# Projection, output, up and down products as four matmuls of 32 weight columns side by side

## The chip, the cores and the metric

The kernel runs on one core of a Trainium2 chip. The metric is the device time of one execution in microseconds (us). Engines: PE is TensorE (PEld its weight loads), DVE is VectorE, ACT is ScalarE, POOL is GpSimd, SP is SyncE, which issues most DMAs.

## The reference

One block of a gated cross-attention layer in float32, B = 4 batches of S = 1024 tokens, width D = 512, 16 heads of 32, feed-forward width 2048:

```
x = x + tanh(g_xattn) * (softmax(Q K^T / sqrt(32), masked) V Wo^T + bo)
        Q = layernorm(x) Wq^T + bq;  K, V = ctx Wk^T + bk, ctx Wv^T + bv
x = x + tanh(g_ffn) * qlinear(gelu(qlinear(layernorm(x), W1, b1)), W2, b2)
qlinear(x, W, b): x and W rounded to 8-bit integers by one scale each,
        integer product, times both scales, + b
```

## The kernel before

It has five stages, one behind the other, each in a block of its own that ends with all engines waiting for one another: `stage_project`, `stage_attend`, `stage_output`, `stage_up`, `stage_down`. Each engine's program is written out by hand, and semaphores tie them together.

`stage_project` goes through eight chunks of 512 tokens, two in each pass of a loop of four passes (`pe.Fori(0, B)`). A chunk has 12 products (four of K, four of V, four of Q), each 128 rows of output by 512 columns. A product is 12 matmuls in one PSUM bank: four pieces of the contraction by three parts (high times high, high times low, low times high of float16 pairs). Among the V products stand the transposes of the normalized x (`turn`, 128x128 float32, 16 a chunk in four lots: two lots behind the first V product, one behind the second and one behind the third). ScalarE takes products and transposes out of PSUM, VectorE splits them in high and low.

`stage_attend` computes scores, maxima, exponentials and their product with V, straight code for 16 groups of four heads. All its matmuls already have 32 weight columns, four of them side by side, each at its own quarter of the array (`tile_position=(0, c)`) and of the output's partitions:

```
for c in range(0, P, DK):
    last = nc.tensor.matmul(ring[slot][c:c + DK, j], qs[buf][:, h, q * P + c:q * P + c + DK],
                            ks[buf][:, h, j * HALF:(j + 1) * HALF], tile_position=(0, c), start=True, stop=True)
```

`stage_output` multiplies by Wo: eight chunks, two a pass of a loop, four products of 12 matmuls each. `stage_up` has 64 units (eight matmuls each, two PSUM banks), straight code, with four bfloat16 transposes of 128x128 (`("T", i)`) behind every second unit until all 32 token tiles are turned (24 of them stand among the units, 8 ahead). ScalarE makes the GELU, SP stores it, VectorE takes its extrema over four units at a time. `stage_down` loads the GELU, VectorE and ScalarE round it, PE multiplies: eight chunks of 64 matmuls, straight code.

In the profile, a matmul of projection is on L259, one of output on L944, of up on L1146, of down on L1355; the transposes are on L266 and L1138.

Of the kernel before, what the change touches and what calls it, by code (L numbers as in the profile page):

```python
# [29 lines left out]
P = 128  # L30
B, S, D, H, DK, F = 4, 1024, 512, 16, 32, 2048
TOK = B * S
DC = D // P
FC = F // P
HALF = 512
GH = P // DK
# [14 lines left out]
def hold(eng, semaphore, value, passed):  # L51

    eng.wait_ge(semaphore, value)
    eng.sem_inc(passed, 1)


def ffn_piece(d, b, s):
# [4 lines left out]
def stage_project(nc, d, k):  # L62

    with ExitStack() as ctx:
# [28 lines left out]
        RING = 6  # L93
        pj = [ctx.enter_context(nc.psum_tensor(f"proj{i}", [P, HALF], F32)) for i in range(RING)]
# [153 lines left out]
        @block.tensor  # L248
        def _(pe):
            pe.sem_inc(projected, 2 * OUT)  # L250
            pe.sem_inc(turned, 2 * DC)

            def product(n, j, lh, ll, rh, rl):


                pe.wait_ge(evacuated, OUT * n + j + 1 + OUT - RING)
                for c in range(DC):
                    for part, (a, w) in enumerate(((lh, rh), (lh, rl), (ll, rh))):
                        last = nc.tensor.matmul(pj[j % RING][:], a(c), w(c), start=(c == 0 and part == 0),  # L259
                                                stop=(c == DC - 1 and part == 2))  # L260
                last.then_inc(projected, 1)

            def turn(n, c):
                pe.wait_ge(xl_ready, DC * n + c + 1 + 2)
                for i in range(4):
                    last = nc.tensor.transpose(tp[c % 2][:, i * P:(i + 1) * P], xn[:, i, c * P:(c + 1) * P], k.id32[:])  # L266
                last.then_inc(turned, 1)

            pe.wait_ge(consts_done, 1)
            pe.wait_ge(lo_done, 1)  # L270
            with pe.Fori(0, B) as b:
                for s in range(2):
                    n = 2 * b + s
                    pe.wait_ge(cl_ready, n + 3)
                    for e in range(4):
                        sl = slice(e * P, e * P + P)
                        product(n, e, lambda c: k.wh[:, 0, c, sl], lambda c: k.wl[:, 0, c, sl],
                                lambda c: ch[:, s, c], lambda c: cl[:, s, c])
                    pe.wait_ge(lo_done, 2)
                    for t in range(4):  # L280
                        sl = slice(t * P, t * P + P)
                        product(n, 4 + t, lambda c: ch[:, s, c, sl], lambda c: cl[:, s, c, sl],
                                lambda c: k.wh[:, 1, c], lambda c: k.wl[:, 1, c])
                        if t == 0:
                            pe.wait_ge(xn_ready, 4 * (n + 3))
                            turn(n, 0)
                        if t < 3:
                            turn(n, t + 1)
                    pe.wait_ge(lo_done, 3)
                    pe.wait_ge(xl_ready, DC * (n + 2))  # L290
                    for e in range(4):
                        sl = slice(e * P, e * P + P)
                        product(n, 8 + e, lambda c: k.wh[:, 2, c, sl], lambda c: k.wl[:, 2, c, sl],
                                lambda c: xh[:, c], lambda c: xl[:, c])
# [574 lines left out]
def stage_output(nc, d, k):  # L869


    with ExitStack() as ctx:
# [5 lines left out]
        w = sb("ffn_w_in", [P, 2, F], F32)  # L878
# [5 lines left out]
        banks = [ctx.enter_context(nc.psum_tensor(f"out_proj{i}", [P, D], F32)) for i in range(8)]  # L884
# [9 lines left out]
        @block.sync  # L894
        def _(sp):
            def load_o(b, s):
                n = 2 * b + s
                cols = slice(s * HALF, (s + 1) * HALF)
                groups = lambda name: d[name].rearrange("(b g) p t -> b p g t", g=GH)[b]
                hold(sp, projected, 4 * (n + 1), sp_passed)  # L900
                sp.dma_start(oh[:, s], groups("OH")[:, :, cols]).then_inc(o_in[s], 16)
                sp.dma_start(ol[:, s], groups("OL")[:, :, cols]).then_inc(o_in[s], 16)


            for s in range(2):
                load_o(0, s)
            with sp.Fori(0, B - 1) as b:
                for s in range(2):
                    load_o(b + 1, s)
                    hold(sp, x2_ready, 4 * (2 * b + s + 3), sp_passed)  # L910
                    load_x(sp, d, k, b + 1, s, x_loaded[s])
# [20 lines left out]
        @block.tensor  # L932
        def _(pe):
            pe.sem_inc(projected, 8)
            with pe.Fori(0, B) as b:
                for s in range(2):
                    n = 2 * b + s
                    pe.wait_ge(o_in[s], 32 * (b + 1))
                    for t in range(4):
                        pe.wait_ge(x2_ready, 4 * n + t + 1)  # L940
                        for g in range(GH):
                            a, al = oh[:, s, g, t * P:(t + 1) * P], ol[:, s, g, t * P:(t + 1) * P]
                            for part, (l, r) in enumerate(((a, k.wh), (a, k.wl), (al, k.wh))):
                                last = nc.tensor.matmul(banks[4 * s + t][:], l, r[:, 3, g], start=(g == 0 and part == 0),  # L944
                                                        stop=(g == GH - 1 and part == 2))
                        last.then_inc(projected, 1)

        @block.scalar
# [78 lines left out]
def stage_up(nc, d, k):  # L1027


    with ExitStack() as ctx:  # L1030
# [8 lines left out]
        xqT = sb("xqT", [P, 2, DC, S], BF16)  # L1039
        g = sb("gelu", [P, NG, S], F32)  # L1040
        coef = sb("scale_shift", [P, 2, TILES], F32)
        par = Params(nc, ctx, "x")
        RING = 4
# [21 lines left out]
        @block.sync  # L1065
        def _(sp):
            for u in range(STORED):
                sp.wait_ge(gelu_done, u + 1)
                sp.dma_start(d["G"][u // FC][u % FC], gelu(u)).then_inc(stored[u % NG], 16)
            for i in range(NG):  # L1070
                sp.wait_ge(stored[i], 16 * STORED // NG)
# [52 lines left out]
        @block.tensor  # L1124
        def _(pe):
            par.across(nc, pe, k, turned, spread)
            for n, (kind, i) in enumerate(FLOW):
                if n >= RING:
                    before, j = FLOW[n - RING]
                    pe.wait_ge(copied if before == "T" else gelu_done, j + 1)  # L1130
                out = ring[n % RING]
                if kind == "T":
                    if i < PER:
                        pe.wait_ge(first_quantized, i + 1)
                    else:
                        pe.wait_ge(quantized, i - PER + 1)
                    for c in range(DC):
                        last = nc.tensor.transpose(out[:, 0].bitcast(BF16)[:, c * P:(c + 1) * P], xq[:, i % NQ, c * P:(c + 1) * P], k.idb[:])  # L1138
                    last.then_inc(xq_turned, 1)
                    continue  # L1140
                tc, m = divmod(i, FC)
                if m == 0:
                    pe.wait_ge(copied, PER * (tc + 1))
                for j in range(2):
                    for c in range(DC):
                        last = nc.tensor.matmul(out[:, j], k.w_int[:, 0, c * F + m * P:c * F + (m + 1) * P],  # L1146
                                                xqT[:, tc % 2, c, j * HALF:(j + 1) * HALF],
                                                start=(c == 0), stop=(c == DC - 1))
                last.then_inc(multiplied, 1)

        @block.scalar
# [86 lines left out]
def stage_down(nc, d, k):  # L1238

    with ExitStack() as ctx:  # L1240
# [7 lines left out]
        g = sb("g_in", [P, NG, Q, HALF], F32)  # L1248
        hq = sb("hq", [P, 2, FC, HALF], BF16)
        gs = sb("gate_scale", [P, 1], F32)  # L1250
        par = Params(nc, ctx, "h")
        banks = [ctx.enter_context(nc.psum_tensor(f"down{i}", [P, D], F32)) for i in range(8)]
# [91 lines left out]
        @block.tensor  # L1344
        def _(pe):
            par.across(nc, pe, k, turned, spread)
            for c in range(CH):
                for i in range(FC):
                    m = ORDER[NQ * c + i // Q][1] * Q + i % Q
                    if i % Q == 0:  # L1350
                        pe.wait_ge(quantized, NQ * c + i // Q + 1)
                    if i == 0 and c >= 2:
                        pe.wait_ge(y_ready, 4 * (c - 1))
                    for t in range(4):
                        last = nc.tensor.matmul(banks[4 * (c % 2) + t][:], hq[:, c % 2, m, t * P:(t + 1) * P],  # L1355
                                                k.w_int[:, 1, m * D:(m + 1) * D], start=(i == 0), stop=(i == FC - 1))
                last.then_inc(multiplied, 1)


# [74 lines left out]
```

## Time and profile before

| | us |
|---|---|
| median of 3 runs | 1582.28 (1577.43 to 1584.48) |
| profiled execution | 1579.47 |
| its span, first to last instruction | 1577.7 |
| PE busy | 1402.0 (89%), 14,575 matmuls |
| PEld busy | 579.6 (37%), 14,598 loads |
| DVE busy | 1291.7 (82%) |
| POOL busy | 930.1 (59%) |
| ACT busy | 868.2 (55%) |

A share of busy time is a mean over stages with different limits. A matmul's busy time overlaps that of the next one, since a new one starts before the last has left the array; what a stream costs is read from the distance of the starts.

### The profile page before, as it was taken

The numbers are of one execution on the slowest core, as the hardware profiler recorded it, in microseconds if no ns is written. First come the engines' busy times: TensorE is split into PE (matmuls) and PEld (weight loads), VectorE is DVE, ScalarE is ACT, GpSimd is POOL, SyncE is SP. The second block draws the span as 40 slices with busy tenths as digits, with TensorE's granted clock in tenths as the row PEclk, the third lists the DMA queues.
The fourth block names the chain that finished last, engine by engine and source line by source line (L and its number), as shares of the span: only waits on it lengthen the run. The fifth ranks groups of instructions, "written<-read, shape, count | busy, mean of one in ns | idle before, by whom it ended". The sixth has DMA issues, their size and how long they took to land. (4 is left out here: it accounts for less than half of the span.)

```text
span 1577.7 us, 34377 instructions
## 1 busy us (share of the span) xinstructions
PE 1402.0 (89%) x14575; PEld 579.6 (37%) x14598; DVE 1291.7 (82%) x1337; ACT 868.2 (55%) x932; POOL 930.1 (59%) x693
## 2 busy tenths in 40 slices
PE   3899999659999999999999999999969839893997
PEld 1344444313333333333333333333324314441443
DVE  7777776388888888888888888888529969999786
ACT  3233323216666666667766767666732458763453
POOL 7222111028888888888888888888936669900000
PEclk9899999889999999999999999999989959996999
DMA  9466555570332133312332133300038506653986
GB/s 293 114 225 214 181 179 192 135 203 9 85 81 66 35 85 88 79 38 65 86 82 62 39 85 82 85 22 13 21 120 277 202 27 255 249 217 113 335 291 220
DMA packets 126921, 207.06 MB, mean 131 GB/s; under 512 B 11956, under 2 KB 65204, under 8 KB 125248
## 3 DMA queue, kind: packets, MB, share of 16 engines
q1 hardware_dynamic: 119616, 187.73, 38.6%
q0 software_dynamic: 3424, 8.95, 1.8%
q10 hardware_dynamic: 3744, 8.39, 1.5%
q8 instruction: 105, 1.72, 0.5%
q14 instruction: 32, 0.26, 0.0%
HBM read 124.29 MB, written 72.35 MB: 125 GB/s over the span
## 5 line engine op out<-in xcount | busy, mean ns | idle before, releaser
L718 POOL TENSOR_TENSOR x<-x 128x512 f32<-128x512 f32 x512 | 673.6, 1328 | 141.3 <-ACT x L759 134.9
L786 DVE TENSOR_REDUCE row_max<-ring 128x1 f32<-128x1024 f32 x512 | 609.9, 1214 | 99.5 <-PE ring L620 97.5
L759 ACT ACTIVATE x<-ring 128x1024 f32<-128x1024 f32 x512 | 514.1, 1024 | 240.5 <-PE ring L682 239.5
L644 PE MATMUL o_acc<-x,v 128*32 128x512 f32 x2048 | 264.4, 592 | 3.2 <-ACT x L759 2.3
L682 PE MATMUL ring<-ffn_w_int 128*32 128x512 f16 x2560 | 194.2, 380 | 6.0 <-DVE row_max L786 6.0
L620 PE MATMUL ring<-ffn_w_int 128*32 128x512 f16 x2560 | 193.8, 379 | 6.1 <-DVE row_max L786 6.1
L620 PE MATMUL ring<-x 128*32 128x512 f16 x1536 | 119.2, 392 | 26.9 <-DMA v<-scratch_V 15.5
L653 PE MATMUL sum_acc<-x,ones 128*32 128x512 f32 x1024 | 132.1, 592 | 1.5 <-POOL x L718 1.5
L1146 PE MATMUL hid<-xqT,ffn_w_int 128*128 128x512 bf16 x499 | 119.6, 394 | 10.2 <-ACT xqT L1176 8.0
L1355 PE MATMUL down<-ffn_w_int,hq 128*128 128x512 bf16 x502 | 113.4, 383 | 15.2 <-ACT hq L1341 14.5
L682 PE MATMUL ring<-x 128*32 128x512 f16 x1536 | 115.4, 380 | 4.2 <-DVE row_max L786 4.1
L682 PEld LDWEIGHTS ring<-ffn_w_int 128*32 128x32 f16 x2560 | 63.1, 96 | 152.5 <-DVE row_max L786 83.2
L229 POOL CAST ctxT_hi<-x 128x2048 f16<-128x2048 f32 x7 | 13.6, 1944 | 168.6 <-PE proj L259 109.8
L1290 POOL DMA_DIRECT2D out<-x x7 | 8.8, 1263 | 170.9 <-DVE x L1316 170.9
L620 PEld LDWEIGHTS ring<-ffn_w_int 128*32 128x32 f16 x2560 | 66.5, 97 | 114.3 <-issue 31.5
L1341 ACT ACTIVATE hq<-g_in,minus_magic 128x2048 bf16<-128x2048 f32 x28 | 56.0, 2002 | 51.8 <-DVE g_in L1310 51.8
L1185 ACT ACTIVATE gelu<-hid,b_cols,x_par 128x1024 f32<-128x1024 f32 x56 | 66.0, 1206 | 29.3 <-PE hid L1146 20.6
L1355 PEld LDWEIGHTS down<-ffn_w_int,hq 128*128 128x128 bf16 x512 | 49.6, 98 | 78.5 <-ACT hq L1341 19.3
L644 PEld LDWEIGHTS o_acc<-x,v 128*32 128x32 f32 x2048 | 59.3, 110 | 51.9 <-ACT x L759 7.0
L1146 PEld LDWEIGHTS hid<-xqT,ffn_w_int 128*128 128x128 bf16 x512 | 50.3, 101 | 69.7 <-ACT xqT L1176 8.3
L620 PEld LDWEIGHTS ring<-x 128*32 128x32 f16 x1536 | 38.7, 98 | 97.2 <-DVE row_max L786 27.8
L682 PEld LDWEIGHTS ring<-x 128*32 128x32 f16 x1536 | 38.9, 96 | 92.6 <-DVE row_max L786 43.7
(181 smaller groups left out, 2063.9 us busy)
## 6 DMA issues: line engine op xcount, KB each, us to landing
scratch_G<-gelu SPq DMA_DIRECT2D x56, 512.0 KB, 2.6
g_in<-scratch_G SPq DMA_DIRECT2D x28, 1024.0 KB, 5.9
x<-in_ctxT SPq DMA_DIRECT2D x8, 1024.0 KB, 6.9
x<-in_x SPq DMA_DIRECT2D x8, 1024.0 KB, 8.8
scratch_V<-x SPq DMA_DIRECT2D x32, 256.0 KB, 3.1
v<-scratch_V SPq DMA_DIRECT2D x16, 512.0 KB, 8.5
out<-x POOLq DMA_DIRECT2D x7, 1024.0 KB, 7.3
ffn_w_int<-scratch_QH SPq DMA_DIRECT2D x20, 256.0 KB, 4.1
```

Source lines behind the costliest of these rows:

```text
L229: nc.gpsimd.tensor_copy(ch[:, s], c_in[:, s]).then_inc(ch_ready, 1)
L620: last = nc.tensor.matmul(ring[slot][c:c + DK, j], qs[buf][:, h, q * P + c:q * P + c + DK], ks[buf][:, h, j * HALF:(j + 1) * HALF], tile_p ...
L644: last = nc.tensor.matmul(oacc[h * DK:(h + 1) * DK], v[buf][:, kt, h * DK:(h + 1) * DK], prob[:, s % 2, h, part], tile_position=(0, h * DK ...
L653: last = nc.tensor.matmul(dacc[h * DK:(h + 1) * DK], k.ones[:], pair[:, s % 2, h], tile_position=(0, h * DK), start=(kp == 0), stop=(kp == ...
L682: last = nc.tensor.matmul(ring[slot][c:c + DK, j], ks[buf][:, h, kt * P + c:kt * P + c + DK], qs[buf][:, h, hf * HALF:(hf + 1) * HALF], ti ...
L718: nc.gpsimd.tensor_tensor(pair[:, s % 2, h], prob[:, s % 2, h, 0], prob[:, s % 2, h, 1], ALU.add).then_inc(pair_done, 1)
L759: nc.scalar.activation(prob[:, s % 2, h], ring[slot][:], ACT.Exp, scale=SM_SCALE).then_inc(exp_done, 1)
L786: nc.vector.tensor_reduce(mraw[:, i:i + 1], ring[slot][:], AX.XY, ALU.max).then_inc(max_done, 1)
L1146: last = nc.tensor.matmul(out[:, j], k.w_int[:, 0, c * F + m * P:c * F + (m + 1) * P], xqT[:, tc % 2, c, j * HALF:(j + 1) * HALF], start=( ...
L1185: nc.scalar.activation(gelu(i), src[:].rearrange("p j t -> p (j t)"), ACT.Gelu, bias=k.b1[:, i % FC:i % FC + 1], scale=par.both).then_inc( ...
L1341: nc.scalar.activation(hq[:, c % 2, q * Q:(q + 1) * Q], piece(i)[0], ACT.Identity, bias=k.minus_magic[:, 0:1]).then_inc(quantized, 1)
L1355: last = nc.tensor.matmul(banks[4 * (c % 2) + t][:], hq[:, c % 2, m, t * P:(t + 1) * P], k.w_int[:, 1, m * D:(m + 1) * D], start=(i == 0), ...
```

## The change

Each matmul of these four places becomes four, each with 32 of the 128 weight columns, at its own column position of the array and with its own quarter of the output's partitions. Rows, moving operand, order, PSUM banks and semaphores stay, and the transposes stay whole.

```diff
+def matmul_by_columns(nc, out, weights, moving, start, stop):
+
+    for c in range(0, P, DK):
+        last = nc.tensor.matmul(out[c:c + DK], weights[:, c:c + DK], moving, tile_position=(0, c), start=start, stop=stop)
+    return last
...
-                        last = nc.tensor.matmul(pj[j % RING][:], a(c), w(c), start=(c == 0 and part == 0),
-                                                stop=(c == DC - 1 and part == 2))
+                        last = matmul_by_columns(nc, pj[j % RING], a(c), w(c), c == 0 and part == 0, c == DC - 1 and part == 2)
...
-                                last = nc.tensor.matmul(banks[4 * s + t][:], l, r[:, 3, g], start=(g == 0 and part == 0),
-                                                        stop=(g == GH - 1 and part == 2))
+                                last = matmul_by_columns(nc, banks[4 * s + t], l, r[:, 3, g], g == 0 and part == 0, g == GH - 1 and part == 2)
...
-                        last = nc.tensor.matmul(out[:, j], k.w_int[:, 0, c * F + m * P:c * F + (m + 1) * P],
-                                                xqT[:, tc % 2, c, j * HALF:(j + 1) * HALF],
-                                                start=(c == 0), stop=(c == DC - 1))
+                        last = matmul_by_columns(nc, out[:, j], k.w_int[:, 0, c * F + m * P:c * F + (m + 1) * P],
+                                                 xqT[:, tc % 2, c, j * HALF:(j + 1) * HALF], c == 0, c == DC - 1)
...
-                        last = nc.tensor.matmul(banks[4 * (c % 2) + t][:], hq[:, c % 2, m, t * P:(t + 1) * P],
-                                                k.w_int[:, 1, m * D:(m + 1) * D], start=(i == 0), stop=(i == FC - 1))
+                        last = matmul_by_columns(nc, banks[4 * (c % 2) + t], hq[:, c % 2, m, t * P:(t + 1) * P],
+                                                 k.w_int[:, 1, m * D:(m + 1) * D], i == 0, i == FC - 1)
```

On PE in projection, at the end of the first V product of a chunk, before the change: products go to `proj`, transposes to `xn_turned`, and a transpose row stands for four matmuls.

```order
L259 MATMUL proj<-w_lo,ctxT_hi 128x512
L259 MATMUL proj<-w_hi,ctxT_lo 128x512
L285 REGISTER_ALU
L264 ISA
L266 MATMUL xn_turned<-identity_f,xn 128x128 x4
L264 REGISTER_ALU
L266 MATMUL xn_turned<-identity_f,xn 128x128 x4
L256 REGISTER_ALU
L259 MATMUL proj<-w_hi,ctxT_hi 128x512
```

The same place after the change.

```order
L60 MATMUL proj<-w_lo,ctxT_hi 32x512 x4
L60 MATMUL proj<-w_hi,ctxT_lo 32x512 x4
L291 REGISTER_ALU
L270 ISA
L272 MATMUL xn_turned<-identity_f,xn 128x128 x4
L270 REGISTER_ALU
L272 MATMUL xn_turned<-identity_f,xn 128x128 x4
L263 REGISTER_ALU
L60 MATMUL proj<-w_hi,ctxT_hi 32x512 x4
```

The order is the same, and the transposes with 128 columns now stand between matmuls with 32.

On PE in stage up, two units (16 matmuls to `hid`) and the transposes of a token tile behind them, before the change and then after it.

```order
L1146 MATMUL hid<-xqT,ffn_w_int 128x512 x16
L1138 MATMUL hid<-identity_bf,xq 128x128 x4
L1146 MATMUL hid<-xqT,ffn_w_int 128x512 x16
L1138 MATMUL hid<-identity_bf,xq 128x128 x4
L1146 MATMUL hid<-xqT,ffn_w_int 128x512 x16
```

```order
L60 MATMUL hid<-xqT,ffn_w_int 32x512 x64
L1143 MATMUL hid<-identity_bf,xq 128x128 x4
L60 MATMUL hid<-xqT,ffn_w_int 32x512 x64
L1143 MATMUL hid<-identity_bf,xq 128x128 x4
L60 MATMUL hid<-xqT,ffn_w_int 32x512 x64
```

Here too 64 matmuls take the place of 16 between the same transposes.

## Rows read from the trace of the kernel before

**Rows 1.** Busy time by stretch: length, PE, PEld, DVE, ACT, POOL, clock, DMA share, GB/s

```profile
24.90:303.00 278.10, 269.88 (x1280) 128.58 (x1280) 198.93 (x316) 85.39 (x138) 61.06 (x48) 0.98 0.56 179
303.00:1158.00 855.00, 803.72 (x11773) 303.20 (x11776) 725.40 (x701) 565.61 (x609) 682.59 (x514) 0.99 0.28 69
1165.00:1253.00 88.00, 82.05 (x373) 36.92 (x374) 72.61 (x99) 26.01 (x13) 49.24 (x13) 0.95 0.76 262
1284.00:1421.00 137.00, 121.29 (x595) 56.14 (x607) 123.98 (x35) 100.88 (x116) 94.33 (x76) 0.93 0.53 215
...
166.80:199.80 33.00, 32.95 (x161) 15.77 (x160) 23.95 (x40) 10.21 (x17) 7.35 (x5) 1.00 0.61 199
```

**Rows 2.** PE's waits in projection: us in total, times, longest

```profile
PE xn_turned L266 <- DVE xnT_lo L405: 8.0, 2, 7.7
```

**Rows 3.** Timeline of VectorE in stage up: start, us, what

```profile
1302.76 4.42 DVE L1121 TENSOR_REDUCE gelu_extrema<-gelu 128x1 f32<-128x4096 f32 x1 [12.91 <-ACT gelu L1185]
1307.09 4.41 DVE L1122 TENSOR_REDUCE gelu_extrema<-gelu 128x1 f32<-128x4096 f32 x1
1311.42 4.41 DVE L1121 TENSOR_REDUCE gelu_extrema<-gelu 128x1 f32<-128x4096 f32 x1
```

**Rows 4.** Timeline of PE in stage up

```profile
1305.22 3.62 PE L1146 MATMUL hid<-xqT,ffn_w_int 128*128 128x512 bf16 x16
1308.67 0.39 PE L1138 MATMUL hid<-identity_bf,xq 128*128 128x128 bf16 x4
1308.89 3.40 PE L1146 MATMUL hid<-xqT,ffn_w_int 128*128 128x512 bf16 x15
```

**Rows 5.** The chain that ended last, in stage down: start, us, what

```profile
1546.42 1.34 DVE g_in L1310
1547.79 2.01 ACT hq L1341
1549.82 5.58 DMA g_in<-scratch_G
...
1567.44 4.93 PE down L1355 x22
```

**Rows 6.** Timeline of PE in projection, two stretches

```profile
25.28 0.63 PE L259 MATMUL proj<-ctxT_lo,w_hi 128*128 128x512 f16 x1
25.70 0.63 PE L259 MATMUL proj<-ctxT_hi,w_lo 128*128 128x512 f16 x1
...
110.68 0.38 PE L259 MATMUL proj<-ctxT_hi,w_lo 128*128 128x512 f16 x1
110.89 0.38 PE L259 MATMUL proj<-ctxT_hi,w_hi 128*128 128x512 f16 x1
```

**Rows 7.** Timeline of PE in attention, its start and later

```profile
318.53 6.38 PE L620 MATMUL ring<-x 128*32 128x512 f16 x56 [15.45 <-DMA v<-scratch_V]
...
708.25 0.60 PE L682 MATMUL ring<-ffn_w_int 128*32 128x512 f16 x8
708.69 0.60 PE L620 MATMUL ring<-ffn_w_int 128*32 128x512 f16 x8
709.12 0.60 PE L682 MATMUL ring<-ffn_w_int 128*32 128x512 f16 x8
```

**Rows 8.** Timeline of PE and its weight loads around transposes in projection

```profile
150.39 1.04 PE L266 MATMUL xn_turned<-identity_f,xn 128*128 128x128 f32 x8
...
151.26 0.38 PE L259 MATMUL proj<-w_hi,ctxT_hi 128*128 128x512 f16 x1
151.27 0.10 PEld L259 LDWEIGHTS proj<-w_lo,ctxT_hi 128*128 128x128 f16 x1
...
153.64 0.38 PE L259 MATMUL proj<-w_hi,ctxT_lo 128*128 128x512 f16 x1
...
154.14 0.65 PE L266 MATMUL xn_turned<-identity_f,xn 128*128 128x128 f32 x4
```

**Rows 9.** Groups of transposes over the whole trace: busy, mean ns of one, idle before

```profile
L266 PE MATMUL xn_turned<-identity_f,xn 128*128 128x128 f32 x128 | 18.8, 280 | 8.2 <-DVE xnT_lo L405 8.0
L1138 PE MATMUL hid<-identity_bf,xq 128*128 128x128 bf16 x128 | 14.0, 240 | 12.7 <-DVE xq L1116 10.7 <-ACT xq L1161 1.4 <-ACT xqT L1176 0.6
```

**Rows 10.** Instruction queue (whole span, attention, projection), a landing, the loop's jump

```profile
q8 instruction: 105, 1.72, 0.5%
...
q8 instruction: 93, 1.52, 0.8%
...
q8 instruction: 2, 0.03, 0.0%
...
scratch_OH<-o_hi SPq DMA_DIRECT2D x32, 128.0 KB, 1.7
...
L271 PEldq COMPARE_BRANCH  x4: 76/210/230, 100.7 to 299.1; - x4
```

## Prediction

> **What bounds the kernel now.** I read the stretches first, to see in which stage TensorE sets the time [rows 1]. Projection (24.9 to 303 us) has PE busy for 269.9 of 278.1 us. The list of its waits holds one of weight, 7.7 us for `xnT_lo` in the first chunk [rows 2]; the rest of the 8.0 us is short. So what a product costs PE there, the program pays. Attention (303 to 1158) is not touched. The output product (1165 to 1253) has PE busy 82 of 88 us. In stage up (1284 to 1421) PE is busy 121 of 137 us, but VectorE has no gap from 1302.76 on: an extremum over four units takes two reductions that start 4.33 us apart, so four units cost it 8.66 us [rows 3], while PE needs 3.67 us for two units and a transpose, 7.34 for four [rows 4]. In stage down the chain that ended last goes through ScalarE, the loads of `g_in` and VectorE, with PE in it for the last products [rows 5].
>
> Next, what one product costs in either form. Whole form, 128 weight columns, 512 moving columns: starts 0.43 us apart while the clock is at its lower level, 0.21 to 0.22 us at the upper one (110.68, 110.89) [rows 6]; I use 0.216 (sixteen products and four transposes in 3.67 us, below). Column form, in attention: two groups of four matmuls start every 0.43 us at the upper level (708.25, 708.69, 709.12), 0.216 a group, and at the lower level 56 matmuls, 14 groups, take 6.38 us: 13 spacings and a last matmul of 0.6, so 0.44 a group [rows 7]. Group and whole matmul thus cost the same in a dense stream, and nothing in the change is gained by streaming.
>
> **The change part by part.** 1. *The stream.* 2,560 matmuls (1,152 projection, 384 output, 512 up, 512 down) become 10,240, with as many weight loads: 7,680 more of each. In a stream each group replaces a matmul at the same 0.216 us: 0. The cover is that four loads of 32 columns lie beside the group before them; attention shows that for runs of some three units, and on average an instruction every 855/23,549 = 36 ns [rows 1]. The new stream needs 8 in 0.216 us, 27 ns each, for tens of us. The cheap bound is 0; the dear one, if 36 ns were the engine's limit, is (8 x 0.036 - 0.216) = 0.07 us for each of the 1,536 groups of projection and output, 110 us. I take 0, because pieces of attention run at 27 ns without falling behind [rows 7].
>
> 2. *Alternation.* Transposes stay whole: four `xn` transposes in three places of each projection chunk (two lots, one, one), and the `xq` transposes of stage up. The array so changes between 128 columns at a time and four times 32, where before it never did inside a stage. No row of before shows such a change. Bound below: 0, if the array takes either form behind the other as it takes transposes behind products now (eight transposes from 150.39 to 151.26, 0.109 each) [rows 8]. Next bound: the matmul behind a change waits until the one before has ended. A product lasts 0.38 us and its successor starts after 0.216 [rows 6], so going in costs 0.16; an `xn` transpose lasts 0.280 and starts 0.109 apart [rows 8, 9], so coming out costs 0.17: 0.33 a place. Dear bound: the weight load, 0.10 us on each side [rows 8], isn't hidden either: 0.53. I take the middle, 0.43, since a load that is queued can go partly beside. Projection has 8 x 3 = 24 places, one of them ahead of the 7.7 us wait: 23 x 0.43 = 9.9 us. Chunks start their last lot late already, as at 154.14 (0.50 us behind the product of 153.64 instead of 0.216) [rows 8]; 0.28 us of slack in each of some four chunks absorbs as much: -1. So 9 us (bounds 0 and 11.5).
>
> The Trainium skill, "TensorEngine Tiling (Array Packing)", section Tiling Modes, says that changing the tiling mode drains TensorE. No run here shows it yet. By that rule alone the term is 23 x 0.33 = 7.6 us, by the rows as they stand anything from 0.
>
> In stage up there are 24 places between units. A place costs 0.38 - 0.216 plus 0.240 - 0.055 = 0.35 us [rows 4, 9], at most 0.55. PE's four units then need 7.34 + 2 x 0.55 = 8.4 us at most, still under VectorE's 8.66, which is the work that hides it. What shows is the one place ahead of VectorE's first reduction: 0.5 us. Without that cover it would be 24 x 0.43 = 10. Output and down have no whole matmuls among the products: 0.
>
> 3. *Code of the loops.* Projection is a loop of four passes. A pass is (1,280 matmuls and as many loads)/4 = 640 instructions. Attention's 23,549 PE instructions go with 93 packets of 16 KB on the instruction queue, one per 253 [rows 1, 10]; the projection's four passes have 2 such packets [rows 10], that is 640/253 = 2.5 fetched once, none in passes two to four, and PE's waits hold no other than those above [rows 2] although the jumps take the sequencer 0.2 us [rows 10]. After the change a pass has (1,152 + 32) x 2 = 2,368 instructions, 9.4 packets. If all of it is still kept, 0. If not, each of three jumps back waits for a fetch. The nearest rows for that are a packet's own time, 0.5% x 16 x 1577.7/105 = 1.2 us, and 1.7 us from issue to landing of a small transfer [rows 10]; with the engines 56% busy in this stage I take 2.0. The queue ahead hides some 0.3. So 3 x 1.7 = 5 us (bounds 0 and 3 x 2 = 6 for one wait per jump). I take 5, as a body 3.7 times as long as any shown to stay is likelier fetched anew than kept. Output's body grows from 192 to 768 instructions, 3.0 packets, near what is shown to be kept: 0. In up and down the code is straight, and a packet comes per 253 instructions, now each 6.8 us instead of 27: 0.
>
> The Trainium skill, "Runtime: NRT & Kernel Launch", section Instruction fetch mechanics, gives PE room for 2,048 instructions and says that a jump outside what is held stalls for a fetch; 2,368 would be over it, 640 was not, and the trace agrees as far as it goes.
>
> Sum: 0 + 9 + 0.5 + 5 = 14.5 us on the profiled execution's 1579.47: 1594. The median of the runs shown is 2.8 us above that execution, so 1596.8, and I say 1596.
>
> **The rivals.** A. *The change costs nothing measurable*: either form follows the other as freely as transposes follow products now, and only the fetch may show: 1582 to 1587. For it: equal spacings in both forms [rows 6, 7]. Against it: nothing in the trace has the two forms side by side. Chance 0.24, of which the 1587 half.
>
> B. *Alternation costs and the loop's code is kept*: 1582.3 + 9.5 = 1592. This is inside my forecast's range and counted with it.
>
> C. *Issue becomes the bound*: the sequencer can't send 8 instructions in 0.216 us for long, or each of the 9.4 packets of a pass waits. At 30 ns an instruction a group costs 0.24, 0.024 x 1,536 = 37 us: 1619; with 1.2 us for each of 4 x 9.4 packets 45 us: 1627. It decides as soon as an instruction takes over 27 ns. Against it: attention's dense pieces. Chance 0.10.
>
> D. *Faster*: four matmuls at once could hold the clock up, or raise it sooner, where whole ones leave it low. The rows show the granted clock at 0.98 in projection and 0.95 in output [rows 1]; the time lost at the lower level is (1 - 0.98) x 278 + 0.05 x 88 = 10 us. All of it back, and none of the costs above, gives 1572. Against it: column form at the start of attention ran at the lower level too (0.44 a group) [rows 7]. It needs over 8 of the 10 us to be 0.5% faster. Chance 0.05.
>
> **How the numbers follow.** Forecast with B: 0.61, from 1585 (half of 0.33 a place, the code kept) to 1601 (both dear bounds: 12 + 0.5 + 6). 0.5% of 1582 is 7.9 us, about what a measurement of this kernel tells from no change. The range over all cases: below 1582 lie D and the lower part of A, some 0.12; above 1612 half of C and what is dearer than my bounds, some 0.08. So 1582 to 1612. Slower: 0.61 x 0.87 + 0.10 = 0.63. Same: the rest of the forecast, 0.08, and A, 0.24: 0.32. Faster: 0.05.
>
> **What would show it.** Step 1: in projection, groups of four start 0.216 us apart between transposes, as the output product's do; a mean above is C. Step 2: from the last group ahead of `xn` transposes to the first transpose 0.38 us or more instead of 0.216, and likewise behind them, with a chunk 1.3 us longer than the 33.0 us of now [rows 1]; VectorE without gaps in up, and the stage no longer than 0.5 us more. Step 3: packets on the instruction queue in every pass (about 38 in projection instead of 2), and a gap of some 2 us in PE at three jumps. Wrong I would be if chunks stay at 33.0 us (A), if attention, output or down change, or if the gaps at the jumps are many us each.

## The result and the profile after

The changed kernel takes 1599.11 us (median of 4 runs, 1598.05 to 1601.51) against 1581.69 us of the kernel before (4 runs, 1577.43 to 1584.48): a ratio of 1.011, 95% interval 1.009 to 1.013, 17.4 us slower. Its profiled execution took 1599.56 us (span 1597.7), 20.1 more than that of before.

The stretches of the changed kernel, in the order of the first four of [rows 1], with columns as there:

```profile
28.20:322.00 293.80, 278.34 (x4736) 136.84 (x4736) 204.90 (x316) 87.16 (x139) 59.00 (x47) 0.98 0.53 168
337.00:1176.00 839.00, 803.96 (x11776) 302.56 (x11772) 728.72 (x699) 564.58 (x608) 681.48 (x514) 0.99 0.27 65
1188.00:1273.00 85.00, 84.39 (x1536) 40.74 (x1536) 75.19 (x101) 27.40 (x14) 51.38 (x14) 0.98 0.76 258
1291.00:1441.00 150.00, 131.24 (x2179) 64.68 (x2179) 134.76 (x58) 110.76 (x128) 99.19 (x80) 0.91 0.49 198
```

From the first product to the first matmul of attention it is 308.7 us (28.21 to 336.89) instead of 293.7 (24.88 to 318.53): 15.0 of the 20 us. From there to the output product -0.8, output and what follows it up to the first transpose of up +0.5, the rest to the end +2.0. The first product starts 3.3 us later. That is not the column form: of all 14 profiles of this document seven start at 28.2 us and seven at 24.7 to 25.0, and either group has kernels with and without column form in projection. In the first group VectorE's short write of the key rows begins 0.2 us behind the start of a memset of GpSimd, in the second 0.5 us ahead of it; what decides between the two isn't shown.

The 3.3 us of the start can't simply be set beside the 15.0, since in this pair the first chunk takes most of them back: PE waits there for VectorE, 5.5 us instead of 7.7. The last lot of transposes of the first chunk is a better point to count from. These rows show it, and the last product of projection, in the changed kernel and then before:

```profile
58.89 0.66 PE L272 MATMUL xn_turned<-identity_f,xn 128*128 128x128 f32 x4
...
321.19 0.39 PE L60 MATMUL proj<-xnT_hi,w_lo 128*32 128x512 f16 x4
```

```profile
58.07 0.62 PE L266 MATMUL xn_turned<-identity_f,xn 128*128 128x128 f32 x4
...
302.70 0.38 PE L259 MATMUL proj<-xnT_hi,w_lo 128*128 128x512 f16 x1
```

Up to this lot the changed kernel is 0.8 us late, and from it to the last product it takes 262.3 us instead of 244.6. So 17.7 of the 20 us lie in the rest of projection, which is what has to be explained.

VectorE at the start, of the changed kernel:

```profile
10.61 1.21 DVE L431 TENSOR_REDUCE any_kept<-q_f 4x1 f32<-4x1024 f32 x1
11.85 3.84 DVE L433 TENSOR_SCALAR x<-q_f,any_kept 4x1024 f16<-4x1024 f32 x1
```

The same operation of before took 1.03 us, from 11.33. PE's waits in projection, of the changed kernel, against [rows 2]:

```profile
PE xn_turned L272 <- DVE xnT_lo L411: 8.2, 4, 5.5
PE proj L60 <- issue: 6.8, 3, 2.5
```

"issue" is new: three times PE stood with nothing to wait for but its own sequencer. The timeline shows the first of them, and the jump on the sequencer beside it [rows 10]:

```profile
105.41 0.39 PE L60 MATMUL proj<-xnT_hi,w_hi 128*32 128x512 f16 x4
105.62 0.39 PE L60 MATMUL proj<-xnT_lo,w_hi 128*32 128x512 f16 x4
105.84 0.39 PE L60 MATMUL proj<-xnT_hi,w_lo 128*32 128x512 f16 x4
108.78 0.40 PE L60 MATMUL proj<-ctxT_hi,w_hi 128*32 128x512 f16 x4 [2.55 <-issue]
109.00 0.48 PE L60 MATMUL proj<-ctxT_lo,w_hi 128*32 128x512 f16 x4
109.24 0.66 PE L60 MATMUL proj<-ctxT_hi,w_lo 128*32 128x512 f16 x4
109.67 0.66 PE L60 MATMUL proj<-ctxT_hi,w_hi 128*32 128x512 f16 x4
...
L277 PEldq COMPARE_BRANCH  x4: 83/3442/3847, 104.7 to 320.0; - x4
...
q8 instruction: 42, 0.69, 0.9%
```

Three things are to be seen. The groups start 0.215 us apart up to the jump, as whole matmuls did. The jump back takes up to 3.85 us instead of 0.23, and PE's next group comes 2.94 us behind the last instead of 0.22. Behind the gap the granted clock falls to its lower level (0.43 us a group) until 112.6. The last row is the code queue in projection: 42 packets instead of 2 [rows 10].

The places of transposes, of the changed kernel (123.21 to 124.55) and then of before (117.15 to 118.24):

```profile
122.99 0.39 PE L60 MATMUL proj<-w_lo,ctxT_hi 128*32 128x512 f16 x4
123.21 0.39 PE L60 MATMUL proj<-w_hi,ctxT_lo 128*32 128x512 f16 x4
123.53 1.09 PE L272 MATMUL xn_turned<-identity_f,xn 128*128 128x128 f32 x8
124.55 0.40 PE L60 MATMUL proj<-w_hi,ctxT_hi 128*32 128x512 f16 x4
...
126.94 0.39 PE L60 MATMUL proj<-w_hi,ctxT_lo 128*32 128x512 f16 x4
127.94 0.66 PE L272 MATMUL xn_turned<-identity_f,xn 128*128 128x128 f32 x4 [0.61 <-DVE xnT_lo L411]
```

```profile
117.15 0.38 PE L259 MATMUL proj<-w_hi,ctxT_lo 128*128 128x512 f16 x1
117.37 1.04 PE L266 MATMUL xn_turned<-identity_f,xn 128*128 128x128 f32 x8
118.24 0.38 PE L259 MATMUL proj<-w_hi,ctxT_hi 128*128 128x512 f16 x1
```

Going in, the first transpose starts 0.32 us behind the last group instead of 0.22; the whole place takes 1.34 us instead of 1.09. A place with four transposes costs as much more: 0.90 us (at 92.5) instead of 0.65 (at 91.0 before). At 127.94 a lot is a full microsecond behind the last group: PE waits for VectorE. It happens in the chunk behind each jump.

Stage up, of the changed kernel, PE and then VectorE, against [rows 3, 4]:

```profile
1323.37 3.64 PE L60 MATMUL hid<-xqT,ffn_w_int 128*32 128x512 bf16 x64
1326.94 0.40 PE L1143 MATMUL hid<-identity_bf,xq 128*128 128x128 bf16 x4
1327.27 3.64 PE L60 MATMUL hid<-xqT,ffn_w_int 128*32 128x512 bf16 x64
...
1320.51 4.42 DVE L1126 TENSOR_REDUCE gelu_extrema<-gelu 128x1 f32<-128x4096 f32 x1 [12.63 <-ACT gelu L1189]
1324.84 4.41 DVE L1127 TENSOR_REDUCE gelu_extrema<-gelu 128x1 f32<-128x4096 f32 x1
1329.17 4.41 DVE L1126 TENSOR_REDUCE gelu_extrema<-gelu 128x1 f32<-128x4096 f32 x1
```

Two units and a transpose cost PE 3.90 us instead of 3.67, and four units still less (7.80) than VectorE's 8.66.

### The profile page after: what moved, and what is told of

It is laid out like the page before. It is cut to its first block and busy times, and to the rows that moved or that the text cites. A ratio compares the mean times of both kernels' runs of the same rounds, so it can differ in the third digit from the quotient of the medians.

```text
span 1597.7 us, 49760 instructions
## 1 busy us (share of the span) xinstructions
PE 1414.8 (89%) x22278; PEld 599.6 (38%) x22278; DVE 1305.9 (82%) x1337; ACT 869.4 (54%) x932; POOL 927.4 (58%) x693
## 5 line engine op out<-in xcount | busy, mean ns | idle before, releaser
L659 PE MATMUL sum_acc<-x,ones 128*32 128x512 f32 x1024 | 132.1, 592 | 1.1 <-POOL x L724 1.1
L60 PE MATMUL down<-ffn_w_int,hq 128*32 128x512 bf16 x2048 | 115.3, 386 | 15.6 <-ACT hq L1345 15.6
L60 PE MATMUL hid<-xqT,ffn_w_int 128*32 128x512 bf16 x2048 | 119.3, 389 | 6.5 <-ACT xqT L1180 6.3
L60 PE MATMUL proj<-ctxT_hi,w_hi 128*32 128x512 f16 x512 | 52.6, 400 | 35.0 <-DVE ctxT_lo L439 28.2
L60 PEld LDWEIGHTS down<-ffn_w_int,hq 128*32 128x32 bf16 x2048 | 54.1, 98 | 76.4 <-ACT hq L1345 20.3
L60 PEld LDWEIGHTS hid<-xqT,ffn_w_int 128*32 128x32 bf16 x2048 | 55.9, 99 | 60.4 <-ACT xqT L1180 6.9
L626 PEld LDWEIGHTS ring<-x 128*32 128x32 f16 x1536 | 38.7, 98 | 97.2 <-DVE row_max L792 27.9
```

The lines of the kernel that those rows point to most:

```text
L60: last = nc.tensor.matmul(out[c:c + DK], weights[:, c:c + DK], moving, tile_position=(0, c), start=start, stop=stop)
L659: last = nc.tensor.matmul(dacc[h * DK:(h + 1) * DK], k.ones[:], pair[:, s % 2, h], tile_position=(0, h * DK), start=(kp == 0), stop=(kp == ...
```

## The experiments

Two theories stood against each other for projection. The first: the loss is the three jumps, whose code isn't kept any more, and a small price at each change between the forms. The second: the column form itself, or its alternation with whole transposes, has all of it, and the gaps are only where it is paid.

**Where it lies.** Projection alone in column form, the other three products whole:

```diff
-                        last = nc.tensor.matmul(pj[j % RING][:], a(c), w(c), start=(c == 0 and part == 0),
-                                                stop=(c == DC - 1 and part == 2))
+                        last = matmul_by_columns(nc, pj[j % RING], a(c), w(c), c == 0 and part == 0, c == DC - 1 and part == 2)
```

> Only projection's products in column form, the other three whole. If the loss lies in projection (jumps whose code is no longer kept, and 94 ns for each change between the forms), this has all of it: 1596 to 1599 us, with three jumps of 3.3 to 3.8 us on the sequencer. Rival, the loss is spread over all column products: projection has 1,152 of 2,560, so some 8 us, 1590.

Measured 1597.87 us against 1583.26 (24 runs), 1.0085 (1.0064 to 1.0106). The sequencer's jumps took 3.44 to 3.63 us. Most of the loss is here. The opposite, the changed kernel with this edit undone:

> Output, up and down in column form, projection whole. If projection has the loss, this stands within 1.5 us of the kernel before: 1581 to 1583. Rival, column form costs down its 2.3 us more and output and up something too: 1584 to 1590.

Measured 1589.96, 1.0041 (1.0027 to 1.0055): 6.7 us slower, which the first theory did not expect. It is taken up at the end of this section.

**The jumps taken away.** In the changed kernel, and as a control in the kernel before:

```diff
-            with pe.Fori(0, B) as b:
+            for b in range(B):
                 for s in range(2):
                     n = 2 * b + s
                     pe.wait_ge(cl_ready, n + 3)
```

> The changed kernel with PE's four passes of projection written out as straight code, so that nothing is jumped back to. If the jumps fetch code anew, the three gaps in PE go, and with them the lower clock behind two of them: 10 us less than the changed kernel, 1589. What is left over the kernel before is the changes between the forms, 48 of 94 ns, 4.5 us, plus what late transposes cost. Rival, alternation has all of the loss and the gaps at the jumps are only where it is paid: 1597 to 1599. Rival, straight code has to be fetched in the same amount and stalls at each packet: over 1600.

> The kernel before with PE's four passes written out as straight code: the control. A pass of 640 instructions is kept, so its jumps cost nothing to take away: 1581 to 1583 by every theory. Were jumps dear in themselves, it would be 5 us or more faster.

Column form without jumps: 1587.67 us, 1.0029 (1.0019 to 1.004); the control: 1580.1, 0.9983 (0.9971 to 0.9995). PE's waits in projection, of the first:

```profile
PE xn_turned L272 <- DVE xnT_lo L411: 9.2, 2, 9.0
```

No "issue" is left, though the code queue brought 36 packets in this stage: code that is fetched ahead of a straight run cost nothing here. The late lots behind the jumps are gone too (two waits, 9.0 of 9.2 us in the first chunk). The last lot of the first chunk and the last product of projection, in the straight column form and then in the control:

```profile
56.59 0.66 PE L272 MATMUL xn_turned<-identity_f,xn 128*128 128x128 f32 x4
...
305.54 0.39 PE L60 MATMUL proj<-xnT_hi,w_lo 128*32 128x512 f16 x4
...
q8 instruction: 36, 0.59, 0.8%
```

```profile
56.42 0.60 PE L266 MATMUL xn_turned<-identity_f,xn 128*128 128x128 f32 x4
...
300.88 0.38 PE L259 MATMUL proj<-xnT_hi,w_lo 128*128 128x512 f16 x1
```

Between these points it is 249.0 us in column form without jumps and 262.3 in the changed kernel: the jumps cost 13.3 us. (From the first product on it is 280.8 against 293.0, only 12.2, but that stretch holds the first chunk too, which no jump has touched and which differs by its start, 24.77 against 28.21, and by its wait, 9.0 against 5.5 us.) The control gives 244.5, the kernel before 244.6, so the alternation costs 4.5 us. The control is 3.2 us faster than before, and its interval just excludes no change. Its projection is 1.8 us shorter in the profile, but all of that lies in the first chunk, ahead of the first jump; behind it the two are equal to 0.2 us. So the jumps of the kernel before cost nothing, and why the control is faster stays open.

**The fetch without the form.** Whole weights, four pieces of 128 moving columns: as many instructions as in column form, no change of form anywhere.

```diff
+def matmul_by_pieces(nc, out, weights, moving, start, stop):
+
+    for c in range(0, 4 * P, P):
+        last = nc.tensor.matmul(out[:, c:c + P], weights, moving[:, c:c + P], start=start and c == 0, stop=stop and c == 3 * P)
+    return last
...
+                        last = matmul_by_pieces(nc, pj[j % RING], a(c), w(c), c == 0 and part == 0, c == DC - 1 and part == 2)
```

> Projection's products with whole weights in four pieces of 128 moving columns: 2,368 instructions a pass as in the changed kernel, but never a change of form. Theory: only the jumps are left, 7.3 us of gaps and some 3 us of lower clock behind two of them: 1591 to 1594, with 3.3 to 3.8 us on the sequencer at three jumps. Rival, the jumps' gap belongs to the column form: 1582 to 1584.

Measured 1600.19, 1.0092 (1.0072 to 1.0113). Its stream, its waits and its jumps:

```profile
150.16 0.39 PE L60 MATMUL proj<-ctxT_hi,w_hi 128*128 128x128 f16 x4
150.39 0.39 PE L60 MATMUL proj<-ctxT_lo,w_hi 128*128 128x128 f16 x4
...
PE proj L60 <- issue: 8.1, 3, 3.0
...
L277 PEldq COMPARE_BRANCH  x4: 83/3314/3752, 107.7 to 324.6; - x4
```

The jumps are as dear as in column form, so they belong to the length of the code. The total is above what I expected, since four pieces take 0.224 us instead of 0.216 (149.94 to 152.18 for ten): 1,152 times that is 9 us, about what is over. From the last lot of the first chunk on its projection takes 264.6 us.

**How much code is kept.** The V products whole (a pass of 1,792 instructions), and only the K products in column form (1,216; `WHOLE` then goes on to 11):

```diff
+        WHOLE = (4, 5, 6, 7)
...
+                        if j in WHOLE:
+                            last = nc.tensor.matmul(pj[j % RING][:], a(c), w(c), start=(c == 0 and part == 0),
+                                                    stop=(c == DC - 1 and part == 2))
+                        else:
+                            last = matmul_by_columns(nc, pj[j % RING], a(c), w(c), c == 0 and part == 0, c == DC - 1 and part == 2)
```

> The changed kernel with projection's four V products whole, so the transposes stand among whole matmuls: one stretch of whole matmuls a chunk instead of three places of transposes, and a pass of 1,792 instructions instead of 2,368. Theory: the pass is kept, the three jumps cost nothing (10 us less with the lower clock behind them) and 16 changes of 48 are left (32 x 0.094 = 3 us less): 1584 to 1587. Rival, the code of a pass is not kept beyond what was shown (640): the jumps stay at 3.3 to 3.8 us on the sequencer, 1596.

> Only the four K products of each projection chunk in column form, all other products of the program but projection's stay as in the changed kernel: a pass has 1,216 instructions, and only 16 changes of form are in projection. A pass of 1,792 was not kept, one of 768 (the output product in column form) was. If 1,216 is kept: jumps 0.2 us on the sequencer and 1583 to 1589. If not: 3.3 to 3.8 us, 1592 to 1597.

With 1,792 instructions 1599.19, 1.0096 (1.0079 to 1.0114); with 1,216 it is 1586.14, 1.0017 (1.0006 to 1.0028). The rows of either, 1,792 first, with the code queue's packets in projection as last row of each:

```profile
PE proj L60 <- issue: 7.0, 3, 2.4
...
L282 PEldq COMPARE_BRANCH  x4: 83/3590/3663, 103.0 to 315.2; - x4
...
q8 instruction: 34, 0.56, 0.8%
...
L282 PEldq COMPARE_BRANCH  x4: 76/213/238, 100.9 to 299.6; - x4
...
q8 instruction: 5, 0.08, 0.1%
```

My theory had 1,792 kept, and it was wrong in that: three gaps as before. A pass of 1,216 is kept, and all other column products of the program stand in that kernel.

**The price of a change.** In the kernel before, every second matmul of the output product in column form, 383 changes in a stage without transposes:

```diff
+                                if (3 * g + part) % 2:
+                                    last = matmul_by_columns(nc, banks[4 * s + t], l, r[:, 3, g], g == 0 and part == 0, g == GH - 1 and part == 2)
+                                else:
```

> The kernel before, but in the output product every second matmul in column form: 32 products of 12 matmuls, each with a change of form to the next, 383 changes, no transposes. Theory, each change costs the matmul behind it 94 ns more in a stage where PE is the bound (82 of 88 us): output 36 us longer, 1616 to 1620, and groups start 0.31 us apart. Rival, 94 ns is what a transpose beside a column matmul costs: output stays at 84 us.

Measured 1621.27, 1.0239 (1.0221 to 1.0257).

```profile
1240.46 0.40 PE L60 MATMUL out_proj<-w_lo,o_hi_in 128*32 128x512 f16 x4
1240.80 0.39 PE L954 MATMUL out_proj<-w_hi,o_lo_in 128*128 128x512 f16 x1
1241.11 0.40 PE L60 MATMUL out_proj<-w_hi,o_hi_in 128*32 128x512 f16 x4
```

Starts are 0.31 to 0.34 us apart instead of 0.216. The output product takes 126.2 us instead of 84.3 between its first and last matmul: 41.9/383 = 0.109 us a change. Behind it 6.2 us come back: PE's one long wait for VectorE ahead of stage up is 11.1 us instead of 17.3, in this kernel and then before:

```profile
PE hid L1216 <- DVE x_top L1227: 11.1, 1, 11.1
...
PE hid L1206 <- DVE x_top L1217: 17.3, 1, 17.3
```

That is most of why the whole is 36.9 us slower and not 41.9. The prediction's bound below for a change, 0, is out by this, and rival A with it; what inside the array the 0.1 us is spent on, no run shows.

**Down, and what is left.** Down alone in column form, and alone in pieces as above:

```diff
-                        last = nc.tensor.matmul(banks[4 * (c % 2) + t][:], hq[:, c % 2, m, t * P:(t + 1) * P],
-                                                k.w_int[:, 1, m * D:(m + 1) * D], start=(i == 0), stop=(i == FC - 1))
+                        last = matmul_by_columns(nc, banks[4 * (c % 2) + t], hq[:, c % 2, m, t * P:(t + 1) * P],
+                                                 k.w_int[:, 1, m * D:(m + 1) * D], i == 0, i == FC - 1)
```

> Only down's products in column form. Theory: with four times the instructions, a 16 KB code packet (1.1 us on one DMA engine) comes every 7 us instead of every 27, and a 1 MB load of g_in, which ends with its slowest engine, meets one more often; so g_in lands in 6.6 to 6.8 us instead of 5.9 and down takes 2 to 4 us more: 1585 to 1587. Rival: down isn't dearer, what the kernel with projection whole had more is chance of its loads or lies in output and up: 1582 to 1584 and landing 5.9.

> Down's products with whole weights (128 columns) but four matmuls of 128 moving columns each, every one with its own weight load: as many instructions as in column form, no column positions. If the code packets delay the loads, this is like column form: landing 6.6 to 6.8 us and down 2 to 4 us dearer. If it is something of the column form itself (its reads, its weight loads), this is like the kernel before: landing 5.9, 1582 to 1584. PE's own stream should stay near 0.22 us for the four.

Measured 1583.46, 1.0002 (0.9988 to 1.0016), and 1584.93, 1.0008 (0.9992 to 1.0024). The loads of `g_in` did land later, 6.5 and 6.3 us against 5.9:

```profile
g_in<-scratch_G SPq DMA_DIRECT2D x28, 1024.0 KB, 6.5
...
g_in<-scratch_G SPq DMA_DIRECT2D x28, 1024.0 KB, 6.3
```

But the time doesn't tell that from nothing, so a price of it is not shown. The later landing itself goes with the number of down's instructions: it is 6.3 to 7.0 us in all seven profiles where down's products are divided and 5.7 to 6.0 in six of the seven where they are whole. The seventh, the kernel with alternating output, has 6.7, so the number isn't the only thing that moves it, and that the code packets are the reason stays an idea. Then output and up together, and up alone:

> Only output and up in column form. The kernel with output, up and down in it was 6.7 us slower than before, down alone 0. If output or up has it (24 places of transposes in up that VectorE should hide): 1588 to 1591. If it needs down too, by when its loads start: 1583 to 1586. Nothing in my ledger of stages gives output or up more than 1 us, so I expect the latter.

> Only up in column form. Output and up together were 4.3 us slower than before by the runs (2.2 to 6.5), though in their profiles both stages take as long as before, and down, itself whole, took 2 us more. If up has it (its profile then should show a longer stretch up to the start of down, or a down stage above 131 us): 1587 to 1589. If output has it, or it was chance: 1583 to 1585.

Together 1588.65, 1.0027 (1.0014 to 1.0041); up alone 1584.16, 0.9998 (0.9984 to 1.0013). So down alone and up alone cost nothing, output with up 4.3 us, all three 6.7 us. Their profiles show no stage that would hold it: output takes 84.3 us before, 85.0 with up, 85.5 with both; down (first to last product) 129.8 before, and 132.1 and 136.9 in these two. Down also took 133.9 us in the kernel with alternating output, whose down is whole, so its length isn't tied to its form. Output alone in column form was not run, and of each kernel there is one profile. Two kernels above speak against a fixed price of these three products: the one with 1,216 instructions a pass has all three in column form, and the K products too, and is only 1.8 us slower than before; the straight column form has everything in column form and is 4.4 us slower, as much as its projection alone explains. These few us stay open, and they differ from kernel to kernel by as much as themselves.

## Why the prediction was right

1. *What bounds, and the stream* (0 us): right. Groups start 0.215 us apart in projection and output over whole products; no engine limit at 27 ns an instruction showed. Rival C is out as a stream, and so is A. Rival D, a clock that column form holds up, doesn't show either: the granted clock is 0.98 in projection in both kernels, and the output product takes 84.0 us instead of 84.3 (its stretch has 0.98 instead of 0.95 because that of before begins 6 us ahead of the first product and the other 0.5 us).

2. *Alternation* (9 us, 0.43 a place): that changes are paid was right, the size was twice too large. A change costs some 0.1 us, a place 0.25, for four transposes as for eight, and the two kernels in straight code differ by 4.5 us in projection; waits that stood there before take up the rest of 23 x 0.25. What was mis-sized is the middle between the bounds, 0.43 a place: neither a matmul's full stay in the array (0.16 and 0.17) nor the weight load on top of it is paid in full. The sign that was set for it, a first transpose 0.38 us or more behind the last group, didn't come either: it is 0.32. (The dear bound of this term should have been 23 x 0.53 - 1 = 11.2 and not 11.5, which changes nothing.) The Trainium skill, "TensorEngine Tiling (Array Packing)", section Tiling Modes, has the direction right (a change of mode is paid), but by the rows the next matmul doesn't wait until the one before has ended: 0.31 us of distance against 0.38 to 0.39 of duration, though ends of matmuls are modelled in the profile and not measured.

3. *Code of the loops* (5 us): right in mechanism and place, much too small in size: 13.3 us. The wait was 3.3 to 3.8 us on the sequencer, not 2.0; some 1.1 of it was hidden by what PE had still queued, not 0.3; and I had priced it alone. PE's three gaps are 2.94, 2.68 and 2.38 us between starts, 7.3 us over a normal distance, so 2.4 a jump where the sum had 1.7; behind two of them the clock is at the lower level for 8 groups each, 0.21 us a group, 3.3; and the lots of transposes at 127.94, 200.2 and 270.9, which come 0.68, 0.90 and 1.33 us later than a change alone explains, are 2.9. Together 13.5, against the 13.3 by which the kernel without jumps is shorter. The Trainium skill, "Runtime: NRT & Kernel Launch", section Instruction fetch mechanics, let me expect that a pass above 2,048 instructions stalls; it does, but one of 1,792 does too, and the measurement decides. No run places the limit closer than between 1,216 and 1,792.

4. *Up and down hidden* (0.5 and 0): right. PE's four units take 7.80 us beside 8.66 of VectorE, and either stage alone in column form measures as before. That leaves the open few us of the last section, on which the sum had nothing.

That the sum came out near, 14.5 expected and 17.4 measured, is luck in its sizes: a term twice too large (9 for 4.5) stood beside one less than half of its size (5 for 13.3). The experiments confirm the two mechanisms and where they act, but neither of the two sizes.

## What to carry to other kernels

More, smaller instructions can cost nothing in a stream and still cost at a loop's jump: count the instructions of a pass, and look at the jump's duration on the sequencer (0.2 us or 3.5). A jump that fetches pays more than its own wait, since the clock and the engine that PE feeds lose their pace behind it; straight code took all of that away here. Such a price is best counted from a point behind the start, where the kernels that are compared run in step. Column form beside whole matmuls pays about 0.1 us per change, so keep one form in a stage, or put the whole ones together.

## What the runs showed of the hardware

- A loop pass of 1,216 PE instructions was kept over its passes (5 packets of code in the stage, jumps of 0.21 to 0.24 us), as was one of 768, in output (jumps of 0.21 to 0.23 us); one of 1,792 and of 2,368 was fetched anew, 34 and 42 packets.
- Four pieces of 128 moving columns, each with its own load of 128 weight columns, stream at 0.224 us against 0.216 for one matmul of 512. Four pieces of 32 weight columns and 512 moving ones stream at 0.216.
- Four or eight transposes of 128x128 float32 between groups of column form take 0.25 us more than between whole matmuls; a change between whole and column form of float16 matmuls costs 0.109 us.
- A short VectorE write of four partitions took 3.84 us where it began 0.2 us behind the start of a memset of GpSimd (seven profiles) and 1.02 to 1.03 us where it began 0.5 us ahead of it (seven profiles), and moved the first product by 3.3 us. Part of that came back: the four kernels with whole projection that start at 28.2 us reach attention at 318.3 to 322.8, those that start by 25.0 at 316.0 to 318.9.
